# One attention head's order of work: five groups of value products made two, score and maximum tiles singly and in turn

## The chip, the cores and the metric

The kernel runs on one core of a Trainium2 chip. The metric is device time in microseconds of one execution, inputs and outputs in the chip's memory. A core has a matrix engine (TensorE, in the profile PE, its weight loads PEld), a vector engine (VectorE, DVE), a scalar engine (ScalarE, ACT), a general one (GpSimd, POOL) and DMA queues, here issued by SyncE (SP). Each engine runs its own instructions in order and waits for the others by semaphores only.

## The reference, cut to what matters

Four batches of 1024 tokens with 128 channels pass a linear attention block and then a second block, in which nearly all the time goes. It is causal softmax attention of eight heads of width 64, whose values and outputs go through one expert per token and head:

```
q = (x @ w_q).reshape(b, n, HEADS, DIM_HEAD); k likewise          # n = 1024, 8 heads, width 64
gates = sigmoid(x @ w_gate); sel = argmax(gates)                   # one of 8 experts
values = einsum('bhne,ehdk,bnd->bhnk', gm, value_experts, x)
sim = where(causal_mask, -max, einsum('bhid,bhjd->bhij', q * SCALE, k))
out = einsum('bhij,bhjk->bhik', softmax(sim), values)
out = einsum('bhne,ehkd,bhnk->bhnd', gm, output_experts, out).sum(over heads)
```

## The kernel before

A loop over the batches (`Fori`, the last one unrolled) holds these stages on TensorE: projections and expert values, then the eight heads, then the output experts (L1185) with the linear attention of the next batch between. The change touches the eight heads alone. All engines walk through the heads h = 0 to 7 in loops of their own.

Work of one head on each engine, tiles of 128 rows, T = 8:

- **TensorE** has four kinds of work. Maximum tiles of head h+1 (`max_tile`, L1030): a first, cheap set of scores, 128 queries by up to 1024 keys, of which only the row maxima are used; each tile ends with a bfloat16 product that adds the causal mask (L1037). Score tiles of head h (`score_tile`, L1064): two products per span (upper and lower parts of the keys), with the mask product L1073 behind. The row (`max_row`, L1045): a transpose of the eight columns of maxima. Values of head h-1 (`av_tile`, L1087): probabilities times values for query tile i, fp32, each product in two halves of 64 columns of the array, 36 x 4 = 144 matmul records a head; i = 0, 1, 2 are 24 records, i = 3 is 16, i = 4 is 20, i = 5 is 24, i = 6, 7 are 60.
- The order of these is a tuple written by hand, `HEAD_ORDER` (L38), read in the loop at L1135. `FIRST_ORDER` serves h = 0. In `max_tiles` and `score_tiles` all tiles named together come first and then their masks together, so ("max", (2, 3)) is two tiles and a pair of masks. Maximum tiles exist for h+1 from 3 to 7 in this stage, so for h = 2 to 6.
- Score tile n (key tile `KEY_ORDER[n]` = 0, 4, 1, 5, 2, 6, 3, 7; 1024, 512, 896, 384, 768, 256, 640, 128 columns) waits for the exponential of tile n-2 (`prob_ready`), whose PSUM banks it takes. The first also waits for the lower keys, for `q_hm_ready` and for the row of maxima in place (`maxrow_in`). Maximum tile n (query tile `MAX_ORDER[n]` = 4, 0, 5, 1, 6, 2, 7, 3; 640, 128, 768, 256, 896, 384, 1024, 512 columns) waits for the reduction of tile n-2 (`max_ready`). `av_tile` with i = 0 or 4 waits until DVE has emptied the bank of the same half for the head before (`o_ready`, L1082).
- **ScalarE** (L552 to 565): for each score tile the exponential into `p_sb` (L559); after tiles 1, 3 and 5 one of three copies of `upper_parts(h + 2, ...)`, which round queries and keys of head h+2 (L518, L520, L522). Before the first exponential it waits for the values of head h-2.
- **VectorE** (L788 to 809): the maxima of head h+1 (L729), `upper_queries(h + 1)` (L749, the profile's CAST), `lower_queries(h + 2)` (L742), `heads_out(h - 1, 0)` and `(h - 1, 1)` (L779, L781, L782: reciprocal of the sums, times the gate, times the products; it frees banks 6 and 7), and `max_row(h + 1)` (L736: the negated maxima, which SyncE then sends into `q_hm` by a DMA, L360).
- **GpSimd** (L404, `lower_keys`): the lower parts of the keys of head h+2, once the last score tile of head h is done.

Of the kernel before, what the change touches and what calls it, by code (L numbers as in the profile page):

```python
# [14 lines left out]
T = N // 128  # L15
LH = 16
LD = C // LH
H, K, E = 8, 64, 8
# [17 lines left out]


HEAD_ORDER = (  # L38
    ("max", (0, 1)), ("values", (0, 1, 2)), ("score", (0,)), ("max", (2, 3)), ("score", (1,)), ("values", (3,)),
    ("score", (2, 3)), ("max", (4, 5)), ("values", (4,)), ("score", (4, 5)), ("max", (6, 7)), ("values", (5,)),  # L40
    ("score", (6, 7)), ("row", ()), ("values", (6, 7)),
# [2 lines left out]
FIRST_ORDER = (  # L44
    ("score", (0,)), ("score", (1,)), ("max", (0, 1)), ("score", (2,)), ("max", (2, 3)), ("score", (3,)),
    ("max", (4, 5)), ("score", (4, 5)), ("max", (6, 7)), ("score", (6, 7)),
)
# [15 lines left out]
def adaln_block(nc, x, w_qk_t, b_q, b_k, lepe_w, lepe_b, w_q, w_k, w_gate, v_exp, o_exp, c_t, w_mod, consts, out):  # L63
# [4 lines left out]
    with ctx:  # L68
# [16 lines left out]
        def own(h):  # L85

            return slice(K * (h % 2), K * (h % 2) + K)
# [374 lines left out]
        def _(act):  # L462
# [48 lines left out]
            def batch(last):  # L511
                def upper_parts(h, step):

                    q, k = qk[own(h), 0, h // 2, :], qk[own(h), 1, h // 2, :]
                    if step == 0:
                        if h >= 3:
                            act.wait_ge(score_ps, upto(score_ps, T * (h - 2)))
                        nc.scalar.activation(q_hl[own(h), h % 3, :], q, ACT.Copy).then_inc(q_hi_ready, 1)  # L518
                    elif step == 1:
                        nc.scalar.activation(k_hh[own(h), h % 3, :], k, ACT.Copy).then_inc(k_hi_ready, 1)  # L520
                    else:
                        nc.scalar.activation(k_hh[other(h), h % 3, :], k, ACT.Copy).then_inc(k_hh_ready, 1)  # L522

                def projected(t):

                    act.wait_ge(proj_ps, upto(proj_ps, t + 1))
                    nc.scalar.activation(qk[:, t % 2, t // 2, :], proj_slot(t), ACT.Copy).then_inc(proj_ready, 1)  # L527

                projected(0)
                projected(1)  # L530
                act.wait_ge(proj_ready, upto(proj_ready, 2))
                upper_parts(0, 0)
                act.wait_ge(top_ready, upto(top_ready, 1))
                nc.scalar.activation(gate[:], top[:], ACT.Exp, scale=-1.0).then_inc(topexp_ready, 1)
                upper_parts(0, 1)
                upper_parts(0, 2)
                act.wait_ge(out_stored, upto(out_stored, 0))
                for n, (t, e) in enumerate(VALUE_ORDER):
                    if e == 0:

                        act.wait_ge(val_ps, upto(val_ps, n + 1))
                        nc.scalar.activation(v_sb[:, t, :, 0:K], tiles(value_slot(n), K), ACT.Copy).then_inc(val_first, 1)  # L542
                    if n in PROJECTED:
                        projected(PROJECTED[n])
                    if n in (10, 12, 14):
                        upper_parts(1, n // 2 - 5)
                    if n in (40, 42, 44):
                        act.wait_ge(proj_ready, upto(proj_ready, 4))
                        upper_parts(2, n // 2 - 20)
                act.wait_ge(proj_ready, upto(proj_ready, 2 * HP))  # L550
                act.wait_ge(x1_kept, upto(x1_kept, 1))
                for h in range(H):  # L552
                    if h >= 2:
                        act.wait_ge(av_ps, upto(av_ps, 2 * (h - 1)))
                    for n, j in enumerate(KEY_ORDER):
                        act.wait_ge(score_ps, upto(score_ps, T * h + n + 1))
                        slot, off = score_slot(j)
                        src = slot[:, 128 * j - off:N - off]
                        nc.scalar.activation(p_sb[:, h % 2, P_AT[j]:P_AT[j + 1]], src, ACT.Exp,  # L559
                                             scale=SCALE).then_inc(prob_ready, 1)  # L560
                        if n in (1, 3, 5) and 3 <= h + 2 < H:
                            upper_parts(h + 2, n // 2)
                        if h == H - 1 and n == 1:
                            act.wait_ge(selT_ps, upto(selT_ps, 1))
                            nc.scalar.activation(selT[:], bank(0, 2)[0:H], ACT.Copy).then_inc(selT_ready, 1)

                for what in (copied, 0), modulated, h_natural, exp_keys, (copied, 1), exp_queries, (copied, 2), \
                        (copied, 3), modulated_2:
                    if isinstance(what, tuple):
                        what[0](what[1])  # L570
                    elif not last:
                        upto.ahead = 1
                        what()
                        upto.ahead = 0
                act.wait_ge(z_used, upto(z_used, HP * E))
                act.wait_ge(gb_ready, upto(gb_ready, 1))
                nc.scalar.activation(yT, bank(0, 2), ACT.Copy, scale=gb_sb[:]).then_inc(yT_ready, 1)
                upto.next_batch()
# [22 lines left out]
        def _(dve):  # L601
# [108 lines left out]
            def batch(b, last):  # L710
# [14 lines left out]
                def maxima(h, ns):  # L725
                    for n in ns:
                        t = MAX_ORDER[n]
                        dve.wait_ge(max_ps, upto(max_ps, T * h + n + 1))
                        v.tensor_reduce(m8[:, h % 2, t:t + 1], max_slot(h, t)[:, 0:128 * (t + 1)], AX.X,  # L729
                                        ALU.max).then_inc(max_ready, 1)  # L730
# [56 lines left out]
                maxima(2, range(T))  # L787
                for h in range(1, H):  # L788
                    if 3 <= h + 1 < H:
                        maxima(h + 1, range(4))  # L790
                    if h + 1 < H:
                        upper_queries(h + 1)
                    if h + 2 < H:
                        lower_queries(h + 2)
                    if 3 <= h + 1 < H:
                        maxima(h + 1, (4, 5))
                    if h == H - 1:
                        v.tensor_copy(gb_sb[:], modb[:, MOD_GB:MOD_GB + 1]).then_inc(gb_ready, 1)
                        dve.wait_ge(gb_ready, upto(gb_ready, 1))
                        if not last:  # L800
                            upto.ahead = 1
                            first_norm(b + 1)
                            upto.ahead = 0
                    heads_out(h - 1, 0)
                    if 3 <= h + 1 < H:
                        maxima(h + 1, (6, 7))
                    if h + 1 < H:
                        max_row(h + 1)
                    heads_out(h - 1, 1)
                if not last:  # L810
# [96 lines left out]
        def _(pe):  # L907
# [99 lines left out]
            def batch(last_batch):  # L1007
# [32 lines left out]
                def max_row(h):  # L1040
                    pe.wait_ge(max_ready, upto(max_ready, T * (h + 1)))
                    if h == 1:
                        pe.wait_ge(maxrow_in, upto(maxrow_in, 16))
                        pe.wait_ge(proj_ready, upto(proj_ready, 2 * HP))
                    nc.tensor.transpose(row_slot(h), m8[:, h % 2, :], ident).then_inc(maxrow_ps, 1)  # L1045
# [79 lines left out]
                for h in range(H):  # L1125
                    if h == 1:
                        pe.wait_ge(val_ready, upto(val_ready, T))
                        pe.wait_ge(mask_ready, upto(mask_ready, 1))
                        pe.wait_ge(maxrow_ready, upto(maxrow_ready, 2))
                    if h == H - 1:  # L1130

                        pe.wait_ge(max_ready, upto(max_ready, T * H))
                        pe.wait_ge(maxrow_ready, upto(maxrow_ready, H))
                        transpose_tiles(0, lambda t: sel[:, t * H:(t + 1) * H], selT_ps, width=H)
                    for what, ns in HEAD_ORDER if h else FIRST_ORDER:  # L1135
                        if what == "max" and (h == 0 or 3 <= h + 1 < H):
                            max_tiles(h + 1 if h else 2, ns)
                        if what == "row" and h + 1 < H:
                            max_row(h + 1)
                        if what == "score":  # L1140
                            score_tiles(h, ns)
                        if what == "values" and h >= 1:
                            for n in ns:
                                av_tile(h - 1, n)
# [151 lines left out]
```

## Time and profile before

| | us |
|---|---|
| median of three runs | 1055.04 |
| lowest, highest | 1053.67, 1055.64 |
| the profiled execution | 1055.64 |
| its span in the trace | 1053.8 |

The page gives TensorE 1003.8 us busy (95% of the span), VectorE 714.3 (68%), ScalarE 374.0 (35%), GpSimd 153.5 (15%). The mean granted clock of TensorE is 0.99 of full speed. The steady heads h = 2 to 6 repeat every 13.8 us, in each of the four batches. A reader looks first at which engine has no idle time in this stage, and then, for each wait of that engine, at what would come last if instructions were put elsewhere.

### The profile page before, as it was taken

What the parts mean: (1) busy time and instruction counts of PE and PEld (TensorE: products, weight loads), DVE (VectorE), ACT (ScalarE), POOL (GpSimd) and SP (SyncE); (2) the same over time, 40 slices, a digit from 0 to 9 for tenths busy, and PEclk for the clock granted to TensorE, in tenths of its full rate; (3) what the DMA queues carried; (4) which work ended last, traced back from release to release, by engine and by line L of the source; (5) the groups of instructions that cost most, each with busy time, mean ns of one, the idle gap of its engine ahead of it and who ended that gap; (6) DMA issues with size and microseconds to landing.
All of it is one profiled execution on the core that took longest, in us unless ns stands there. A gap on an engine that the chain in (4) does not pass through costs nothing.

```text
span 1053.8 us, 23079 instructions
## 1 busy us (share of the span) xinstructions
PE 1003.8 (95%) x8640; PEld 709.2 (67%) x8640; DVE 714.3 (68%) x1244; ACT 374.0 (35%) x486; POOL 153.5 (15%) x94
## 2 busy tenths in 40 slices
PE   6499899999999999999999989999999998999997
PEld 4377688875557768886546767888555776887643
DVE  4679856656768966645786886666666897664563
ACT  3252265432043246632114316554202424554100
POOL 2601411000000231110000131110001022110000
PEclk9699999999999999999999999999999999999999
DMA  9300000000200000000020000000011000000000
GB/s 247 109 1 1 2 2 2 3 2 1 100 22 2 1 2 2 2 3 2 0 100 23 1 1 2 2 2 3 1 59 42 1 1 2 2 2 2 2 0 21
DMA packets 15408, 20.46 MB, mean 19 GB/s; under 512 B 1345, under 2 KB 14018, under 8 KB 14658
## 3 DMA queue, kind: packets, MB, share of 16 engines
q1 hardware_dynamic: 15154, 18.54, 5.9%
q8 instruction: 77, 1.26, 0.5%
q10 hardware_dynamic: 144, 0.39, 0.1%
q14 instruction: 33, 0.27, 0.1%
HBM read 14.60 MB, written 4.19 MB: 18 GB/s over the span
## 4 chain that ended last, share of the span: by engine, by line
PE 86%; DVE 4%; issue 4%; ACT 3%; POOL 1%; DMA 1%; DVEq 0%; ACTq 0%; SPq 0%; POOLq 0%
PE PS L1185 21%; PE PS L1064 15%; PE PS L1087 13%; PE PS L1030 7%; PE PS L1112 5%; PE PS L1114 5%; PE PS L1113 5%; PE PS L915 4%; PE PS L1003 3%; PE PS L1037 1%; PE PS L1073 1%; DVE v_sb L761 1%; DVE m L729 1%; POOL v_lo L392 1%; ACT p_sb L559 1%
## 5 line engine op out<-in xcount | busy, mean ns | idle before, releaser
L559 ACT ACTIVATE p_sb<-PS 128x1024 f32<-128x1024 f32 (+7 forms) x256 | 155.3, 648 | 237.2 <-PE PS L1073 236.6
L1185 PE MATMUL PS<-qk,o_w 128*128 128x512 f32 x512 | 229.9, 598 | 0.2 <-DVE o_sb L782 0.2
L729 DVE TENSOR_REDUCE m<-PS 128x1 f32<-128x640 f32 (+7 forms) x256 | 183.6, 748 | 66.1 <-PE PS L1037 65.9
L828 DVE SCALAR_TENSOR_TENSOR qk<-PS,qk 128x1024 f32<-128x1024 f32 x128 | 149.4, 1215 | 38.0 <-PE PS L1159 37.1
L1185 PEld LDWEIGHTS PS<-qk,o_w 128*128 128x128 f32 x512 | 94.3, 191 | 108.1 <-issue 103.1
L1087 PE MATMUL PS<-v_sb,p_sb 128*64 128x65 f32 x4608 | 166.7, 225 | 0.0
L761 DVE COPY_PREDICATED v_sb<-p_sb,PS 128x512 f32<-128x512 uint32 x224 | 153.5, 734 | 12.5 <-PE PS L1114 12.2
L1087 PEld LDWEIGHTS PS<-v_sb,p_sb 128*64 128x64 f32 x4608 | 146.2, 138 | 16.8 <-issue 2.4
L1064 PE MATMUL PS<-q_hl,k_hh 128*128 128x512 f32 (+3 forms) x384 | 126.4, 383 | 9.9 <-DVE v_sb L761 5.6
L404 POOL TENSOR_TENSOR k_l<-qk,k_hh 64x1024 fp32r<-64x1024 f32 x32 | 75.9, 2373 | 234.1 <-PE PS L1073 232.8
L1112 PE MATMUL PS<-v_hi,h_hi 128*128 128x512 f32 x256 | 107.8, 421 | 1.3 <-ACT v_sb L542 1.1
L1064 PE MATMUL PS<-q_hm,k_l 128*128 128x512 f32 (+3 forms) x384 | 107.6, 346 | 0.0
L1030 PE MATMUL PS<-k_hh,q_hl 128*128 128x512 f32 (+3 forms) x384 | 103.0, 362 | 2.1 <-DVE m L729 2.1
L1114 PE MATMUL PS<-v_hi,p_rounded 128*128 128x512 f32 x256 | 101.2, 395 | 0.0
L1113 PE MATMUL PS<-v_lo,h_hi 128*128 128x512 f32 x256 | 100.7, 393 | 0.0
L1064 PEld LDWEIGHTS PS<-q_hm,k_l 128*128 128x128 f32 x384 | 72.4, 189 | 11.3
L1064 PEld LDWEIGHTS PS<-q_hl,k_hh 128*128 128x128 f32 x384 | 62.5, 189 | 20.9 <-issue 9.8
L1030 PEld LDWEIGHTS PS<-k_hh,q_hl 128*128 128x128 f32 x384 | 64.9, 190 | 13.9 <-DVE m L729 4.0
L422 POOL TENSOR_TENSOR v_sb<-v_sb,gate 128x512 f32<-128x512 f32 x32 | 41.1, 1296 | 222.0 <-DVE v_sb L761 222.0
L527 ACT ACTIVATE qk<-PS 128x1024 f32<-128x1024 f32 x32 | 32.9, 1027 | 87.4 <-PE PS L1003 87.4
L509 ACT ACTIVATE qk<-PS 128x1024 f32<-128x1024 f32 x16 | 16.3, 1021 | 128.4 <-PE PS L915 128.4
L779 DVE RECIPROCAL rden<-PS 128x4 f32<-128x4 f32 x64 | 11.4, 178 | 71.1 <-PE PS L1087 71.1
(145 smaller groups left out, 1031.5 us busy)
## 6 DMA issues: line engine op xcount, KB each, us to landing
v_lo<-v_lower SPq DMA_DIRECT2D x3, 2048.0 KB, 7.8
x_sb<-x SPq DMA_DIRECT2D x4, 512.0 KB, 4.7
qk<-v_exp SPq DMA_DIRECT2D x1, 2048.0 KB, 10.7
o_w<-o_exp SPq DMA_DIRECT2D x4, 512.0 KB, 13.7
v_lower<-v_lo SPq DMA_DIRECT2D x1, 2048.0 KB, 6.2
out<-v_sb SPq DMA_DIRECT2D x4, 512.0 KB, 3.3
qk<-consts SPq DMA_DIRECT2D x1, 640.0 KB, 10.0
q_hm<-mrow SPq DMA_DIRECT2D x32, 4.0 KB
```

Of the source, the lines that this page charges most:

```text
L404: nc.gpsimd.tensor_tensor(k_l1[own(h), h % 2, :], qk[own(h), 1, h // 2, :], k_hh[own(h), h % 3, :].bitcast(f32), ALU.subtract).then_inc(k_ ...
L559: nc.scalar.activation(p_sb[:, h % 2, P_AT[j]:P_AT[j + 1]], src, ACT.Exp, scale=SCALE).then_inc(prob_ready, 1)
L729: v.tensor_reduce(m8[:, h % 2, t:t + 1], max_slot(h, t)[:, 0:128 * (t + 1)], AX.X, ALU.max).then_inc(max_ready, 1)
L761: v.copy_predicated(v_sb[:, t, :, 0:K], pick, tiles(value_slot(n), K)).then_inc(val_picked, 1)
L828: v.scalar_tensor_tensor(z[:, n % Z_SLOTS, :], bank(4, 2), float(e), oT[:, p % 2, :], ALU.is_equal, ALU.mult).then_inc(z_ready, 1)
L1030: mm(dst[:, at:to], q, k_hh[:, h % 3, at:to], start=True, stop=True)
L1064: mm(dst[:, at - off:to - off], k[:, j * 128:(j + 1) * 128], q[:, at:to], start=start, stop=True, skip_group_check=not start)
L1087: last = mm(dst[q:q + 64], p_sb[:, h % 2, at + q:at + q + 64], v_sb[:, j, h, :], start=j == 0, stop=j == i)
L1112: mm(value_slot(n), hi, v_hi[:, e, :], start=True, stop=False)
L1113: mm(value_slot(n), hi, v_lo[:, e, :], start=False, stop=False)
L1114: mm(value_slot(n), lo, v_hi[:, e, :], start=False, stop=True).then_inc(val_ps, 1)
L1185: last = mm(bank(i), o_w[:, n, :], z[:, n % Z_SLOTS, i * 512:(i + 1) * 512], start=n == 0, stop=n == HP * E - 1)
```

## The change

Three loops over the heads are put in another order; no instruction is added or taken away. `HEAD_ORDER` becomes a new list for h = 2 to 6; the old one, now `NARROW_ORDER`, stays for h = 1 and h = 7. In the new list the values of head h-1 stand in two groups, (0, 1, 2) at the start, behind (6, 7) of the head before without anything between, and (3, 4, 5) near the end; the maximum and score tiles alternate singly, apart from maximum tiles 1 and 2, which stay a pair. ScalarE does the first two copies of `upper_parts(h + 2)` ahead of the first exponential of the head and the third behind tile 3, for h = 1 to 5. VectorE does all eight maxima first, then `lower_queries`, `max_row`, `heads_out(h - 1, 0)`, `upper_queries` and `heads_out(h - 1, 1)`, for h = 2 to 6.

```diff
--- before.py
+++ after.py
@@ -36,6 +36,11 @@
 
 
 HEAD_ORDER = (
+    ("values", (0, 1, 2)), ("max", (0,)), ("score", (0,)), ("max", (1, 2)), ("score", (1,)), ("max", (3,)),
+    ("score", (2,)), ("max", (4,)), ("score", (3,)), ("max", (5,)), ("score", (4,)), ("max", (6,)), ("score", (5,)),
+    ("max", (7,)), ("score", (6,)), ("values", (3, 4, 5)), ("score", (7,)), ("row", ()), ("values", (6, 7)),
+)
+NARROW_ORDER = (
     ("max", (0, 1)), ("values", (0, 1, 2)), ("score", (0,)), ("max", (2, 3)), ("score", (1,)), ("values", (3,)),
     ("score", (2, 3)), ("max", (4, 5)), ("values", (4,)), ("score", (4, 5)), ("max", (6, 7)), ("values", (5,)),
     ("score", (6, 7)), ("row", ()), ("values", (6, 7)),
@@ -553,13 +558,16 @@
                     if h >= 2:
                         act.wait_ge(av_ps, upto(av_ps, 2 * (h - 1)))
                     for n, j in enumerate(KEY_ORDER):
+                        if n == 0 and 3 <= h + 2 < H:
+                            upper_parts(h + 2, 0)
+                            upper_parts(h + 2, 1)
                         act.wait_ge(score_ps, upto(score_ps, T * h + n + 1))
                         slot, off = score_slot(j)
                         src = slot[:, 128 * j - off:N - off]
                         nc.scalar.activation(p_sb[:, h % 2, P_AT[j]:P_AT[j + 1]], src, ACT.Exp,
                                              scale=SCALE).then_inc(prob_ready, 1)
-                        if n in (1, 3, 5) and 3 <= h + 2 < H:
-                            upper_parts(h + 2, n // 2)
+                        if n == 3 and 3 <= h + 2 < H:
+                            upper_parts(h + 2, 2)
                         if h == H - 1 and n == 1:
                             act.wait_ge(selT_ps, upto(selT_ps, 1))
                             nc.scalar.activation(selT[:], bank(0, 2)[0:H], ACT.Copy).then_inc(selT_ready, 1)
@@ -787,13 +795,13 @@
                 maxima(2, range(T))
                 for h in range(1, H):
                     if 3 <= h + 1 < H:
-                        maxima(h + 1, range(4))
-                    if h + 1 < H:
+                        maxima(h + 1, range(T))
+                    elif h + 1 < H:
                         upper_queries(h + 1)
                     if h + 2 < H:
                         lower_queries(h + 2)
                     if 3 <= h + 1 < H:
-                        maxima(h + 1, (4, 5))
+                        max_row(h + 1)
                     if h == H - 1:
                         v.tensor_copy(gb_sb[:], modb[:, MOD_GB:MOD_GB + 1]).then_inc(gb_ready, 1)
                         dve.wait_ge(gb_ready, upto(gb_ready, 1))
@@ -803,8 +811,8 @@
                             upto.ahead = 0
                     heads_out(h - 1, 0)
                     if 3 <= h + 1 < H:
-                        maxima(h + 1, (6, 7))
-                    if h + 1 < H:
+                        upper_queries(h + 1)
+                    elif h + 1 < H:
                         max_row(h + 1)
                     heads_out(h - 1, 1)
                 if not last:
@@ -1132,7 +1140,7 @@
                         pe.wait_ge(max_ready, upto(max_ready, T * H))
                         pe.wait_ge(maxrow_ready, upto(maxrow_ready, H))
                         transpose_tiles(0, lambda t: sel[:, t * H:(t + 1) * H], selT_ps, width=H)
-                    for what, ns in HEAD_ORDER if h else FIRST_ORDER:
+                    for what, ns in HEAD_ORDER if 2 <= h < H - 1 else NARROW_ORDER if h else FIRST_ORDER:
                         if what == "max" and (h == 0 or 3 <= h + 1 < H):
                             max_tiles(h + 1 if h else 2, ns)
                         if what == "row" and h + 1 < H:
```

## Rows read from the trace of the kernel before

**Rows 1.** The page, part 1: busy time, share of the span and instructions.

```profile
PE 1003.8 (95%) x8640; PEld 709.2 (67%) x8640; DVE 714.3 (68%) x1244; ACT 374.0 (35%) x486; POOL 153.5 (15%) x94
```

**Rows 2.** Busy time of each engine in 25 us of steady heads, then clock and DMA.

```profile
400.00:425.00 25.00, 25.00 (x373) 20.35 (x373) 16.28 (x32) 13.64 (x21) 4.73 (x2) 1.00 0.01 2
```

**Rows 3.** Timeline, TensorE, one steady head: start us, us, engine, line, operation, count.

```profile
418.67 0.27 PE L1045 MATMUL PS<-cst,m 128*8 128x128 f32 x1
418.87 1.97 PE L1087 MATMUL PS<-v_sb,p_sb 128*64 128x65 f32 x60
420.77 0.67 PE L1030 MATMUL PS<-k_hh,q_hl 128*128 128x512 f32 x3
421.28 0.28 PE L1037 MATMUL PS<-causal_b,ident_b 128*128 128x128 bf16 x2
421.50 0.92 PE L1087 MATMUL PS<-v_sb,p_sb 128*64 128x65 f32 x24
422.35 0.74 PE L1064 MATMUL PS<-q_hl,k_hh 128*128 128x512 f32 x2
422.93 0.63 PE L1064 MATMUL PS<-q_hm,k_l 128*128 128x512 f32 x2
423.40 0.23 PE L1073 MATMUL PS<-causal_tb,ident_b 128*128 128x128 bf16 x1
423.44 0.71 PE L1030 MATMUL PS<-k_hh,q_hl 128*128 128x512 f32 x3
423.99 0.28 PE L1037 MATMUL PS<-causal_b,ident_b 128*128 128x128 bf16 x2
424.09 0.47 PE L1064 MATMUL PS<-q_hl,k_hh 128*128 128x512 f32 x1
...
424.64 0.23 PE L1073 MATMUL PS<-causal_tb,ident_b 128*128 128x128 bf16 x1
...
432.48 0.27 PE L1045 MATMUL PS<-cst,m 128*8 128x128 f32 x1
```

**Rows 4.** Timeline of the same head: GpSimd, VectorE and one exponential of ScalarE.

```profile
418.99 2.37 POOL L404 TENSOR_TENSOR k_l<-qk,k_hh 64x1024 fp32r<-64x1024 f32 x1 [11.43 <-PE PS L1073]
419.07 0.28 DVE L736 TENSOR_SCALAR mrow<-PS 8x128 fp32r<-8x128 f32 x1 [0.47 <-PE PS L1045]
...
421.11 0.28 DVE L781 TENSOR_TENSOR rden<-rden,gate 128x4 f32<-128x4 f32 x1
...
421.42 0.42 DVE L782 TENSOR_TENSOR o_sb<-PS,rden 128x256 f32<-128x256 f32 x1
...
423.67 1.02 ACT L559 ACTIVATE p_sb<-PS 128x1024 f32<-128x1024 f32 x1 [3.98 <-PE PS L1073]
...
425.58 0.69 DVE L749 CAST q_hm<-q_hl 64x1024 fp32r<-64x1024 f32 x1
...
429.34 0.17 DVE L779 RECIPROCAL rden<-PS 128x4 f32<-128x4 f32 x1
...
429.55 0.17 DVE L781 TENSOR_TENSOR rden<-rden,gate 128x4 f32<-128x4 f32 x1
```

**Rows 5.** Timeline of head 1 of the same batch, its first 4 us.

```profile
381.58 0.87 ACT L559 ACTIVATE p_sb<-PS 128x640 f32<-128x640 f32 x2 [1.07 <-PE PS L1073]
381.76 2.37 POOL L404 TENSOR_TENSOR k_l<-qk,k_hh 64x1024 fp32r<-64x1024 f32 x1 [5.11 <-PE PS L1073]
382.27 2.41 DVE L749 CAST q_hm<-q_hl 64x1024 fp32r<-64x1024 f32 x1
...
385.16 0.68 PE L1064 MATMUL PS<-q_hl,k_hh 128*128 128x384 f32 x2
385.60 1.06 ACT L518 ACTIVATE q_hl<-qk 64x1024 fp32r<-64x1024 f32 x1
```

**Rows 6.** Groups by line and shape, ScalarE: busy us, mean ns of one.

```profile
L559 ACT ACTIVATE p_sb<-PS 128x768 f32<-128x768 f32 x32 | 26.0, 812 | 25.4 <-PE PS L1073 25.3
...
L559 ACT ACTIVATE p_sb<-PS 128x384 f32<-128x384 f32 x32 | 15.5, 485 | 0.8 <-PE PS L1073 0.8
```

## Prediction

> **What bounds the kernel now.** I read the page's busy times first, then the busy times by stretch, then the timeline of one steady head. TensorE is busy 95% of the span and without any idle time in the steady heads [rows 1, 2]. A head repeats from one row transpose (L1045) to the next, 418.67 to 432.48, so 13.81 us [rows 3]. The reader is to see that the starts of TensorE's rows follow each other without a gap: a head costs what its stream of products costs, and it can only become shorter if the stream packs better, and longer if something is late. VectorE, ScalarE and GpSimd all have slack here [rows 2], but an engine with slack can still be late at one place.
>
> I call R the start of the row transpose of a head and count from it.
>
> **Stream, the part that gains.** Group of values: 60 records take 418.87 to 420.77 = 1.90 us, 24 take 421.50 to 422.35 = 0.85 [rows 3]. The slope is 1.05 / 36 = 0.029 us a record, so each group has a fixed 0.15 us. Entering one from a pair of masks takes 0.22 (421.28 to 421.50), while a pair of masks to another product takes 0.10 (423.99 to 424.09): 0.12 more. The two 512-column products behind a group take 0.58 (422.35 to 422.93), behind masks 0.55 (424.09 to 424.64), undisturbed 0.47 (422.93 to 423.40) [rows 3]: 0.03 more. A group thus costs 0.30 us over its records. Five a head become two: 3 x 0.30 = 0.90 us saved.
>
> Masks: a single mask costs 0.04 (423.40 to 423.44), 0.08 in the next products (0.55 against 0.47) and 0.01 in the one before: 0.13. A pair costs 0.10 + 0.08 + 0.01 = 0.19. Two singles for one pair are 0.07 to 0.08 more. A head has four pairs of maximum and three pairs of score masks before and one pair after: six are split, 0.46 us. The net is 0.44 us saved in each head with h = 2 to 6. No row shows a single mask behind 128 or 256 columns in this stage, so I hold 0.30 to 0.60 possible. Over 5 heads: 2.20 us a batch, 8.8 us in four batches.
>
> **ScalarE, head 1.** Tiles keep the old order there, but two copies of 1.06 us now stand ahead of the first exponential. The last exponentials of head 0 end at 381.58 + 0.87 = 382.45; two copies end at 384.59, the 1024-column exponential of 1.02 at about 385.65, and score tile 2, which waits for it and started at 385.16, starts at 385.70 [rows 4, 5]. TensorE is 0.54 us late, and ScalarE sets the pace of that head later on, so nothing is won back: 0.54 a batch.
>
> **ScalarE, heads 2 to 5.** The two copies wait for the values of head h-2 (end about R + 2.1) and are done at R + 4.3; the first score tile, below, is not done before. They are free, also under both rivals, where it ends at about R + 4.3. The third copy now stands between exponentials 3 and 4. From the mask of score tile 3: 0.27 to the exponential (423.40 to 423.67, rows of the same kind) [rows 3, 4], 0.485, copy 1.06, exponential 0.81 [rows 5, 6], some 0.05 for the semaphore (my estimate, dependent VectorE rows lie 0.03 apart [rows 4]): 2.68. TensorE gets to score tile 6, which waits for it, after 3968 columns (maximum 5, score 4, maximum 6, score 5, maximum 7) at 0.235 a 512 = 1.82, five starts behind masks at 0.08 and six masks at 0.04: 2.47. So it waits 0.2 us in four heads a batch: 0.8. With the copy as short or tiles slower by 0.1 it is 0.1 to 0.3.
>
> **VectorE, the part that loses.** Before, `heads_out(h-1, 0)` ran in the middle of the head, far from GpSimd's copy. Now it stands behind `max_row`, and that is just where GpSimd works: its `lower_keys` starts behind the last score tile, at 418.99 = R + 0.32, and ends at R + 2.69 [rows 4]. The negated row stays where it was, 0.40 to 0.68 behind R, so the DMA behind it on SP moves nowhere. Then the reciprocal (0.17) and the small product L781, 4 elements a partition, rden times gate, which is ready at R + 0.91.
>
> What does L781 cost beside GpSimd? Alone it takes 0.17, in the row after R 0.28, and this row ends at 421.39 against GpSimd's 421.36 [rows 4]; 20 of its 64 runs are like this one, all meeting the last 0.26 us of GpSimd's copy. It looks like a wait for GpSimd's end. The same is seen at full length in head 1: the CAST began 0.51 behind GpSimd's start and took 2.41 instead of 0.69; it ended at 384.68, which is 0.55 behind GpSimd's end at 384.13 [rows 4, 5]. Both follow one law: such an operation ends at GpSimd's end plus its own time less 0.14. The bounds for L781 at its new place are 0.28 (the most it has been seen to take) and 1.8 us. I take the long one, since the CAST row is the nearest in where it meets the copy, and the L781 row ends with the copy.
>
> The Trainium skill, SBUF — State Buffer, section "SBUF: two separate sides", states that VectorE operations in a 2-port mode, or with two SBUF inputs against a GpSimd operation that reads SBUF, and GpSimd's own share a pair of ports as an exclusive lock, held for the whole instruction. By its letter each loser would pay its full own time behind the copy, 0.14 more than these rows, and the sum would be 16 x 0.14 = 2.3 us higher.
>
> So L781 ends at R + 2.71, the product L782 (0.42) at R + 3.17, and TensorE may write bank 6 from R + 3.22. Who waits: `av_tile` with i = 0 of the next head, which since the two groups have met comes at R + 0.20 + 1.75 = R + 1.95 (60 records without the fixed part), and all of TensorE behind it. That is 1.27 us of idle TensorE. In the old order the group (3) stood a whole half head between. On VectorE, `upper_queries` (0.69) follows at R + 3.9, when GpSimd is done, ahead of the first score tile at R + 4.5; `heads_out(h-1, 1)` ends at about R + 4.75, the first reduction (0.81) at about R + 5.6, and maximum tile 2, which needs it, comes at about R + 5.75. These hide in TensorE's new wait. The row of maxima was in place within 3.68 us of R before (422.35 less 418.67, no idle) [rows 3], the score tile now comes at R + 4.5. `lower_queries` moves in front of the row but has over 2 us there.
>
> GpSimd's copy falls there for h = 2 to 5: four waits a batch, 4 x 1.27 = 5.08 us. In head 6 there is no copy of keys, so no wait.
>
> **Sum.** A batch: -2.20 + 0.54 + 0.80 + 5.08 = +4.22 us; four: +16.9. The profiled execution took 1055.64 (span 1053.8 and 1.8 around), so 1072.5; against the median of 1055.04 that is 1071.9. What follows the heads is bound by TensorE and only shifts. Stream terms move it by 3 us either way, the third copy by 1.6, the wait by 1.5.
>
> **Rival A: only the long operation waits.** If L781 takes 0.28 also early in the copy, heads_out(0) ends at R + 1.65 and no value tile waits. The CAST then meets the copy and ends at 2.69 + 0.55 = R + 3.24, about when the first score tile is due (R + 3.27, late by under 0.1). `heads_out(h-1, 1)` ends at R + 4.1, the reduction at R + 4.85, but maximum tile 2 is due at R + 4.48: in all 0.46 us a head. A batch: -2.20 + 0.54 + 0.80 + 1.84 = +0.98; 1055.04 + 3.9 = 1058.9. For it: no row shows L781 early in a copy, and it is tiny. Against: its end tied to GpSimd's.
>
> **Rival B: nobody waits for GpSimd.** If the ties in the rows are chance or VectorE comes first, the first reduction is in time, and -2.20 + 0.54 + 0.80 = -0.86 a batch is left: 1055.04 - 3.4 = 1051.6, faster. It decides if L781 ends before R + 1.45 and the CAST before about R + 2.8. Against it: the CAST at 2.41, four of 32 like it.
>
> **Rival C: the packing gain fails.** If each single tile costs 0.15 us more than I take, the 0.44 is gone, and the forecast's wait comes on top: 1071.9 + 8.8 = 1080.7. Every transition in my sum but the small-column ones has a row, so this is unlikely.
>
> **How the numbers follow.** Forecast 0.80, A 0.08, B 0.07, C 0.05. The range 1066.5 to 1077.0 is the forecast's with its bounds (0.80); the rest is left out. A run can tell about 0.2% (2.1 us) from no change: faster is B, 0.07; slower is the forecast, C and most of A, whose 3.9 us lies near that edge, 0.90; same 0.03.
>
> **What the profile will show.** Right if TensorE idles some 1.27 us before the first L1087 behind the row in heads 3 to 6, released by L782; if L781 lasts about 1.8 us there, ending with GpSimd's L404; if steady heads repeat every 14.8 to 14.9 us and head 6 is shorter; if L1087's idle time sums to some 20 us. Wrong if L781 stays at 0.28, or if idle time stands before L1030 or L1064 instead (A), or if the head falls to 13.6 us or less (B).

## The result and the profile after

The changed kernel takes 1070.04 us (median of four runs, 1068.59 to 1071.41) against 1055.34 us (1053.67 to 1055.92): 1.0145 times the time before, 95% interval 1.0127 to 1.0164. It is slower by 14.7 us; 16.9 us were forecast. The trace of its profiled execution spans 1068.8 us against 1053.8, at the same mean granted clock of 0.99.

The page of the changed kernel, parts 1 and 5 (L1095 is L1087 of before, L790 is L782, L789 is L781):

```profile
PE 1001.0 (94%) x8640; PEld 697.1 (65%) x8640; DVE 742.4 (69%) x1244; ACT 377.5 (35%) x486; POOL 153.3 (14%) x94
...
L1095 PE MATMUL PS<-v_sb,p_sb 128*64 128x65 f32 x4608 | 157.3, 224 | 16.7 <-DVE o_sb L790 16.7
```

The same group of products on the page of the kernel before:

```profile
L1087 PE MATMUL PS<-v_sb,p_sb 128*64 128x65 f32 x4608 | 166.7, 225 | 0.0
```

TensorE is busy 2.8 us less than in [rows 1], in a span 15 us longer. Its value products had no idle time before them; now it is 16.7 us, all of it released by VectorE's o_sb. VectorE is busy 28 us more with the same 1244 instructions, so some of them got longer. The same stretch as in [rows 2], busy time by engine:

```profile
400.00:425.00 25.00, 23.90 (x327) 18.17 (x327) 17.77 (x29) 14.39 (x21) 2.87 (x2) 1.00 0.01 2
```

The timeline of the changed kernel around one row transpose (L1053, so R = 424.16), all engines, weight loads and some other lines left out ("..."); it answers to [rows 3, 4]:

```profile
424.16 0.27 PE L1053 MATMUL PS<-cst,m 128*8 128x128 f32 x1
...
424.36 1.97 PE L1095 MATMUL PS<-v_sb,p_sb 128*64 128x65 f32 x60
...
424.48 2.36 POOL L409 TENSOR_TENSOR k_l<-qk,k_hh 64x1024 fp32r<-64x1024 f32 x1 [12.26 <-PE PS L1081]
424.56 0.28 DVE L744 TENSOR_SCALAR mrow<-PS 8x128 fp32r<-8x128 f32 x1 [1.00 <-PE PS L1053]
424.76 0.16 DVE L787 RECIPROCAL rden<-PS 128x4 f32<-128x4 f32 x1
...
424.96 1.90 DVE L789 TENSOR_TENSOR rden<-rden,gate 128x4 f32<-128x4 f32 x1
...
426.90 0.42 DVE L790 TENSOR_TENSOR o_sb<-PS,rden 128x256 f32<-128x256 f32 x1
427.24 0.68 DVE L757 CAST q_hm<-q_hl 64x1024 fp32r<-64x1024 f32 x1
427.38 0.92 PE L1095 MATMUL PS<-v_sb,p_sb 128*64 128x65 f32 x24 [1.05 <-DVE o_sb L790]
...
428.66 0.70 PE L1072 MATMUL PS<-q_hl,k_hh 128*128 128x512 f32 x2
```

L789 (L781 of before), a product of four elements a partition, takes 1.90 us where it took 0.17 in its old place (429.55 in [rows 4]), and ends at 426.86, 0.02 behind GpSimd's copy (426.84). Over 16 heads the 1.73 us make 27.7, about what VectorE is busier. L790 follows, and TensorE takes up its values at 427.38 = R + 3.22; the forecast had R + 2.71, 3.17 and 3.22. The next value record was due at R + 1.95, behind the 60 of (6, 7), and came 1.27 us later (the profile counts 1.05 us of it as idle, from the modelled end of the last record, 426.33). This wait stands in heads 3 to 6 of each of the four batches, 16 in all, at 1.26 to 1.27 us: 20.3 us.

The rows of the transposes give the heads: a head is counted from the transpose of the head before to its own. Before they were 13.8 us apart; now, in the second batch (timeline of the changed kernel, TensorE; 424.16 stands above):

```profile
395.93 0.27 PE L1053 MATMUL PS<-cst,m 128*8 128x128 f32 x1
...
409.55 0.27 PE L1053 MATMUL PS<-cst,m 128*8 128x128 f32 x1
...
439.02 0.27 PE L1053 MATMUL PS<-cst,m 128*8 128x128 f32 x1
...
453.64 0.27 PE L1053 MATMUL PS<-cst,m 128*8 128x128 f32 x1
```

Head 2 takes 13.62 us, less than before, since the first wait stands behind the row of head 2. Head 3 takes 14.61 (409.55 to 424.16), head 4 14.86, head 5 14.62, and head 6 (not shown) 14.76, or 14.62 to 14.64 in the last two batches.

### The profile page after: what moved, and what is told of

It reads as the page before. It is cut to its first block, busy times and chain, and to the rows that moved or that the text cites. A ratio compares the mean times of both kernels' runs of the same rounds, so it can differ in the third digit from the quotient of the medians.

```text
span 1068.8 us, 23055 instructions
## 1 busy us (share of the span) xinstructions
PE 1001.0 (94%) x8640; PEld 697.1 (65%) x8640; DVE 742.4 (69%) x1244; ACT 377.5 (35%) x486; POOL 153.3 (14%) x94
## 3 DMA queue, kind: packets, MB, share of 16 engines
q8 instruction: 77, 1.26, 0.5%
## 4 chain that ended last, share of the span: by engine, by line
PE 81%; DVE 8%; issue 5%; ACT 4%; POOL 1%; DVEq 0%; DMA 0%; ACTq 0%; POOLq 0%
PE PS L1193 21%; PE PS L1072 14%; PE PS L1095 10%; PE PS L1038 7%; PE PS L1120 5%; PE PS L1122 5%; PE PS L1121 5%; PE PS L923 4%; PE PS L1011 3%; DVE rden L789 3%; ACT p_sb L567 2%; PE PS L1081 1%; PE PS L1045 1%; DVE v_sb L769 1%; DVE m L737 1%
## 5 line engine op out<-in xcount | busy, mean ns | idle before, releaser
L567 ACT ACTIVATE p_sb<-PS 128x1024 f32<-128x1024 f32 (+7 forms) x256 | 160.6, 650 | 221.5 <-PE PS L1081 218.7
L1095 PE MATMUL PS<-v_sb,p_sb 128*64 128x65 f32 x4608 | 157.3, 224 | 16.7 <-DVE o_sb L790 16.7
L1095 PEld LDWEIGHTS PS<-v_sb,p_sb 128*64 128x64 f32 x4608 | 143.0, 138 | 30.4 <-DVE o_sb L790 20.3
L1072 PE MATMUL PS<-q_hl,k_hh 128*128 128x512 f32 (+3 forms) x384 | 130.2, 393 | 10.6 <-DVE v_sb L769 5.6
L1038 PE MATMUL PS<-k_hh,q_hl 128*128 128x512 f32 (+3 forms) x384 | 117.8, 376 | 2.1 <-DVE m L737 2.1
L409 POOL TENSOR_TENSOR k_l<-qk,k_hh 64x1024 fp32r<-64x1024 f32 x32 | 75.7, 2367 | 245.1 <-PE PS L1081 243.9
L1072 PE MATMUL PS<-q_hm,k_l 128*128 128x512 f32 (+3 forms) x384 | 110.3, 346 | 0.0
L1120 PEld LDWEIGHTS PS<-v_hi,h_hi 128*128 128x128 f32 x256 | 48.8, 191 | 10.6 <-ACT v_sb L547 2.5
```

What stands on the lines that cost most here:

```text
L409: nc.gpsimd.tensor_tensor(k_l1[own(h), h % 2, :], qk[own(h), 1, h // 2, :], k_hh[own(h), h % 3, :].bitcast(f32), ALU.subtract).then_inc(k_ ...
L1038: mm(dst[:, at:to], q, k_hh[:, h % 3, at:to], start=True, stop=True)
L1072: mm(dst[:, at - off:to - off], k[:, j * 128:(j + 1) * 128], q[:, at:to], start=start, stop=True, skip_group_check=not start)
L1095: last = mm(dst[q:q + 64], p_sb[:, h % 2, at + q:at + q + 64], v_sb[:, j, h, :], start=j == 0, stop=j == i)
L1120: mm(value_slot(n), hi, v_hi[:, e, :], start=True, stop=False)
```

## The experiments

There are two theories to tell apart. The forecast's: L789 and what follows wait for GpSimd's copy, and only VectorE's order made that so. The rivals: it is late or slow for another cause, or the new list of tiles is itself at fault (C). All times below are medians beside runs of the kernel before on the same chip (1055.2 to 1056.0 us).

**e1, the suspected cause taken away.**

```diff
-                nc.gpsimd.tensor_tensor(k_l1[own(h), h % 2, :], qk[own(h), 1, h // 2, :],
-                                        k_hh[own(h), h % 3, :].bitcast(f32), ALU.subtract).then_inc(k_lo_ready, 1)
+                w = 64 if h >= 4 else N
+                nc.gpsimd.tensor_tensor(k_l1[own(h), h % 2, 0:w], qk[own(h), 1, h // 2, 0:w],
+                                        k_hh[own(h), h % 3, 0:w].bitcast(f32), ALU.subtract).then_inc(k_lo_ready, 1)
```

> The changed kernel, in which GpSimd's copy of the lower keys of heads 4 to 7 takes 64 columns in place of 1024 (the rest of those lower keys is left out). Theory (the product rden times gate of VectorE, L789, waits for the end of GpSimd's copy, and TensorE's values behind it): each of the 16 waits of 1.27 us before L1095 goes, so 1070.0 - 16 x 1.27 = 1049.7 us, L789 at 0.17 us everywhere, idle before L1095 near 0. Rival (the operation is late for its place in VectorE's own order, or slow for another reason than GpSimd): 1068 to 1070 us, the waits stay.

Measured: 1049.54 us, 0.9954 of before (0.9939 to 0.9970). No idle time is left before the values, and heads 3, 5 and 6 take 13.33 or 13.34 us. Timeline of e1 at the same place:

```profile
403.35 0.32 POOL L410 TENSOR_TENSOR k_l<-qk,k_hh 64x64 fp32r<-64x64 f32 x1 [11.26 <-PE PS L1082]
...
403.83 0.17 DVE L790 TENSOR_TENSOR rden<-rden,gate 128x4 f32<-128x4 f32 x1
```

VectorE's order is unchanged, only GpSimd's operation is shorter, and the product is back at 0.17 us. That refutes the rival.

**e2, half of it.** The same edit with `w = 512`.

> The changed kernel, in which GpSimd's copy of the lower keys of heads 4 to 7 takes 512 of 1024 columns (the rest is left out). Theory: the copy takes about 1.2 us and ends at R + 1.52 (R: start of the row transpose), L789 ends 0.02 behind it, L790 at R + 1.99, TensorE may go on at R + 2.04 where it is due at R + 1.95: a wait of about 0.1 in place of 1.27 us, 1070.0 - 16 x 1.17 = 1051.3 us; L789 takes about 0.75 us. Rival (the lock is not held for the whole operation, or its length does not matter): L789 at 1.9 us or at 0.3 us, 1070 or below 1050 us.

Measured: 1052.47 us, 0.9973 (0.9960 to 0.9986). Timeline of e2 (row transpose at 403.91):

```profile
404.23 1.27 POOL L410 TENSOR_TENSOR k_l<-qk,k_hh 64x512 fp32r<-64x512 f32 x1 [11.25 <-PE PS L1082]
...
404.71 0.81 DVE L790 TENSOR_TENSOR rden<-rden,gate 128x4 f32<-128x4 f32 x1
405.56 0.42 DVE L791 TENSOR_TENSOR o_sb<-PS,rden 128x256 f32<-128x256 f32 x1
```

The product ends at 405.52, again 0.02 behind the copy's end (405.50). Copy lengths of 1.27 and 2.36 us give 0.81 and 1.90 us for the same product: its end is tied to the copy's end. In e1, where the copy of 0.32 us is over (403.67) before the product starts, it takes 0.17. The copy is 0.07 longer than I took, and so is the wait that is left: o_sb ends at R + 2.07 in place of 1.99. In 16 places that is 1.1 us, and the time is 1.2 us over the expected.

**e3, the first output ahead of the row.** VectorE's order alone:

```diff
-                    if 3 <= h + 1 < H:
-                        max_row(h + 1)
 ...
                     heads_out(h - 1, 0)
+                    if h + 1 < H:
+                        max_row(h + 1)
                     if 3 <= h + 1 < H:
                         upper_queries(h + 1)
-                    elif h + 1 < H:
-                        max_row(h + 1)
                     heads_out(h - 1, 1)
```

> The changed kernel with VectorE's first heads_out of a head put ahead of the negated row (max_row), upper_queries left behind it. Theory: L789 is done long before GpSimd starts, the 1.27 us before L1095 go; but the CAST now meets the copy, ends 0.55 us behind it at R + 3.24, and the first reduction of the next head ends at R + 4.8 where maximum tile 2 is due at R + 4.5: about 0.4 us before L1038 and 0.05 before L1072 in four heads a batch, 1049.7 + 16 x 0.45 = 1057 us. Rival (only L789's place matters, the CAST costs nothing): 1050 us.

Measured: 1056.62 us, 1.0019 (1.0004 to 1.0034). Timeline of e3, with the row transpose at 404.85:

```profile
404.23 0.17 DVE L789 TENSOR_TENSOR rden<-rden,gate 128x4 f32<-128x4 f32 x1
...
405.18 2.36 POOL L409 TENSOR_TENSOR k_l<-qk,k_hh 64x1024 fp32r<-64x1024 f32 x1 [11.23 <-PE PS L1079]
...
405.56 2.53 DVE L757 CAST q_hm<-q_hl 64x1024 fp32r<-64x1024 f32 x1
```

This is rival A's world made on purpose: the product is free, the CAST waits 2.53 us and ends 0.55 us behind the copy (408.09 against 407.54), as in [rows 5]. Maximum tile 2 starts some 0.25 to 0.39 us late and the score tile before it 0.05, and heads 3 and 4 take 13.86 and 14.01 us in this batch. All that the new list of tiles gains in these heads is lost again, and the kernel is 1.5 us slower than the one before.

**e4, both ahead of the row.** As e3, with `upper_queries(h + 1)` in front of `heads_out(h - 1, 0)`.

> The changed kernel with upper_queries and the first heads_out both ahead of the negated row on VectorE. Theory: nothing that meets GpSimd's copy is waited for by TensorE; the stream's saving is left: about 1049.7 us, steady heads at 13.4 to 13.6 us, idle before L1095 and L1038 as in the kernel before. Rival (the list of tiles, not VectorE's order, makes the changed kernel slow): above 1060 us.

Measured: 1049.25 us, 0.9944 (0.9923 to 0.9966). Heads 3 to 6 take 13.34, 13.60, 13.34 and 13.33 us. Timeline of e4, VectorE and GpSimd, with the row transpose at 416.05:

```profile
416.30 0.17 DVE L789 TENSOR_TENSOR rden<-rden,gate 128x4 f32<-128x4 f32 x1
...
416.38 2.37 POOL L409 TENSOR_TENSOR k_l<-qk,k_hh 64x1024 fp32r<-64x1024 f32 x1 [10.97 <-PE PS L1079]
```

The list of tiles is not at fault: with VectorE's work ahead of the copy, the changed kernel is 6 us faster than the one before. It is a narrow escape: in two heads of each batch, as here, the product is issued only 0.08 to 0.09 us ahead of the copy.

**e5, the control.** The edit of e1 in the kernel before.

> Control: the kernel before, in which GpSimd's copy of the lower keys of heads 4 to 7 takes 64 columns in place of 1024 (the rest is left out). Theory: in the old order nobody on TensorE's path waits for the copy, so 1055.3 us as before, within 1 us; L781 at 0.17 where it was 0.28. Rival (the copy costs the heads time in general): 1050 us or less.

Measured: 1055.70 us, 1.0004 (0.9992 to 1.0017). In the old order the length of the copy costs TensorE nothing that can be measured. In the trace the product L781 takes 0.17 us in the 16 places where the copy is short and it took 0.27 or 0.28 before, so the longer row of [rows 4] was a wait for the copy too.

**e6, ScalarE's order alone, in the kernel before.**

```diff
                     for n, j in enumerate(KEY_ORDER):
+                        if n == 0 and 3 <= h + 2 < H:
+                            upper_parts(h + 2, 0)
+                            upper_parts(h + 2, 1)
                         act.wait_ge(score_ps, upto(score_ps, T * h + n + 1))
 ...
-                        if n in (1, 3, 5) and 3 <= h + 2 < H:
-                            upper_parts(h + 2, n // 2)
+                        if n == 3 and 3 <= h + 2 < H:
+                            upper_parts(h + 2, 2)
```

> The kernel before with ScalarE's order of the changed kernel alone (two copies of upper_parts ahead of a head's first exponential, the third behind tile 3). The prediction's price: 0.54 us in head 1, nothing in the others, whose score tile 4 comes late enough: 4 x 0.54 = 2.2 us, 1057.5 us. Rival, from the trace of the changed kernel (from the row of head 1 to that of head 2 25.09 to 25.13 us against 24.81 to 24.97): 0.12 to 0.31 us a batch, part is won back at score tile 6: 1055.9 to 1056.5 us.

Measured: 1057.03 us, 1.0009 (0.9994 to 1.0024), about 1 us more; the interval (-0.6 to +2.5 us) holds both prices. The trace does. TensorE's waits for ScalarE's exponentials (total us, times, longest):

```profile
PE PS L1067 <- ACT p_sb L562: 4.5, 16, 0.5
```

Before they were 3.4 us in 12 waits. From the last row transpose ahead of the heads to the one in head 1 it is 25.10 to 25.12 us, against 24.81 to 24.97 before. Score tile 2 starts 0.43 us late, which is a fourth wait in each batch, but 0.12 us is won back at score tile 6, where TensorE had waited before. That makes 0.31. The rest of the difference stood there already: in two batches of the kernel before, the first score tile of head 1 came 0.15 us later than in the others. All heads from 2 on keep their 13.80 us.

**e7, the same in the good order.** As e4, with ScalarE's old order in head 1.

> The changed kernel with upper_queries and the first heads_out ahead of the negated row, and ScalarE's old order in head 1. Against the same without the last: 0.12 to 0.31 us less a batch by the trace, 0.54 by the prediction: 1048.5 to 1049.2, or 1047.5 us.

Measured: 1048.92 us, 0.9938 (0.9923 to 0.9953): 0.3 us less than e4, less than the spread of either. In the trace that stretch is 24.78 to 24.96 us again, so the 0.12 to 0.3 a batch is what this part costs by the traces; the times alone don't show it.

**e8, the third copy later.** As e7, and:

```diff
-                        if n == 3 and 4 <= h + 2 < H:
+                        if n == 5 and 4 <= h + 2 < H:
                             upper_parts(h + 2, 2)
```

> As the one before, with the third copy of upper_parts behind exponential 5 in heads 2 to 5 in place of behind exponential 3. Theory: the wait of 0.25 us before score tile 6, seen in two heads of each batch of the changed kernel, goes: 8 x 0.25 = 2 us less, 1046.5 to 1047.2 us, and TensorE has no idle time in heads 2 to 6. Rival (the copy behind exponential 5 makes the exponentials of the last two tiles late for the values or the next head): no gain, or 1 to 2 us more.

Measured: 1065.16 us, 1.0108 (1.0083 to 1.0134), 16 us slower in place of 2 faster. The wait before score tile 6 did go: heads 2, 4 and 6 take 13.33 to 13.38 us. But heads 3 and 5 take 15.44 to 15.6 us, and one of them 17.04. Timeline of e8 at the transposes 405.82 and 422.86:

```profile
406.14 2.35 POOL L409 TENSOR_TENSOR k_l<-qk,k_hh 64x1024 fp32r<-64x1024 f32 x1 [10.99 <-PE PS L1081]
...
406.19 2.33 DVE L791 TENSOR_TENSOR rden<-rden,gate 128x4 f32<-128x4 f32 x1
...
408.90 0.27 DVE L746 TENSOR_SCALAR mrow<-PS 8x128 fp32r<-8x128 f32 x1
...
423.10 0.17 DVE L791 TENSOR_TENSOR rden<-rden,gate 128x4 f32<-128x4 f32 x1
...
423.18 2.37 POOL L409 TENSOR_TENSOR k_l<-qk,k_hh 64x1024 fp32r<-64x1024 f32 x1 [14.69 <-PE PS L1081]
```

Without the 0.25 us of waiting TensorE is earlier at the row of heads 2 and 4, VectorE has less time before it, and the product, issued 0.22 to 0.23 us ahead of the copy in e7, now meets its very start. Issued 0.04 us behind the copy's start it takes 2.33 us; issued 0.09 us ahead it takes 0.17 (0.05 and 0.08 by the rounded lines). The lost race costs more here, as the negated row stands behind it: L746 comes at R + 3.08 in place of 0.78, so the DMA is late as well: of the 2.1 us that such a head takes longer, 1.26 stand before the values and 0.85 before the first score tile. TensorE's waits in e8 (total us, times, longest):

```profile
PE PS L1095 <- DVE o_sb L792: 8.3, 8, 1.0
...
PE PS L1072 <- DMA q_hm<-mrow: 5.3, 8, 0.8
```

The head of 17.04 us, which is the one in the timeline above (405.82 to 422.86), has a second cause: behind its waits the granted clock of TensorE fell. The other seven heads with these waits kept full speed. A stretch of e8 with its busy times; the third figure from the end is the granted clock:

```profile
411.20:414.80 3.60, 3.60 (x12) 2.48 (x12) 0.75 (x3) 1.02 (x1) 0.00 (x0) 0.53 0.02 5
```

The mean of 0.53 of full speed says that nearly all of this stretch ran at the lower level, 1.2 GHz, and the head is 1.6 us longer than its fellows. My expectation for this run had looked only at ScalarE.

**e9, out of reach of the copy.** As e8, with `upper_queries` back in the gap behind the first four maxima:

```diff
-                        maxima(h + 1, range(T))
-                    elif h + 1 < H:
+                        maxima(h + 1, range(4))
+                    if h + 1 < H:
                         upper_queries(h + 1)
+                    if 3 <= h + 1 < H:
+                        maxima(h + 1, range(4, T))
                     if h + 2 < H:
                         lower_queries(h + 2)
-                    if 3 <= h + 1 < H:
-                        upper_queries(h + 1)
```

> As e8, with upper_queries back behind the first four maxima on VectorE, so that the first heads_out comes 0.7 us earlier. Theory (in e8 the product L789 was issued 0.04 us behind the start of GpSimd's copy in two heads of a batch and waited 2.33 us for its end, in the other two it was ahead of it by 0.09 us and did not wait): now it is issued 0.5 us ahead of the copy and never waits; all steady heads at 13.33 to 13.36 us, and e7's time less 8 x 0.26 = 2.1 us: 1046 to 1047.5 us. Rival (the third copy behind exponential 5 is what made e8 slow, through the maxima or the exponentials): 1060 us or more, the waits stay.

Measured: 1046.14 us, 0.9919 (0.9900 to 0.9938): 9 us faster than the kernel before and some 24 faster than the changed one. Timeline of e9, TensorE's transposes, and then VectorE and GpSimd around the first of them:

```profile
402.53 0.27 PE L1053 MATMUL PS<-cst,m 128*8 128x128 f32 x1
...
415.87 0.27 PE L1053 MATMUL PS<-cst,m 128*8 128x128 f32 x1
...
429.20 0.27 PE L1053 MATMUL PS<-cst,m 128*8 128x128 f32 x1
...
442.53 0.27 PE L1053 MATMUL PS<-cst,m 128*8 128x128 f32 x1
```

```profile
402.17 0.17 DVE L791 TENSOR_TENSOR rden<-rden,gate 128x4 f32<-128x4 f32 x1
...
402.85 2.36 POOL L409 TENSOR_TENSOR k_l<-qk,k_hh 64x1024 fp32r<-64x1024 f32 x1 [10.97 <-PE PS L1081]
```

Every head with h = 2 to 6 takes 13.33 to 13.36 us. The product is issued 0.68 us ahead of the copy.

**e10, one part alone, in the kernel before.** In heads 2 to 6 `heads_out(h - 1, 0)` moves from before `maxima(h + 1, (6, 7))` to behind `max_row(h + 1)`; nothing else changes.

> The kernel before with one thing changed: in heads 2 to 6 VectorE does the first heads_out behind the negated row in place of before the last two maxima. Theory: L781 now waits for GpSimd's copy (about 1.8 to 1.9 us), bank 6 is free at R + 3.22, and the values (0, 1, 2), due at R + 0.20 + 1.90 + 0.73 = R + 2.83 in the old list, wait about 0.4 us in four heads a batch: 16 x 0.4 = 6.4 us, 1061.5 to 1063 us (the first reduction of the next head comes late too and may add up to 0.1 us a head). Rival (the wait needs the new list of tiles): 1055 to 1056 us.

Measured: 1060.17 us, 1.0046 (1.0028 to 1.0064). Timeline of e10:

```profile
420.79 2.37 POOL L404 TENSOR_TENSOR k_l<-qk,k_hh 64x1024 fp32r<-64x1024 f32 x1 [11.83 <-PE PS L1076]
...
421.27 1.91 DVE L781 TENSOR_TENSOR rden<-rden,gate 128x4 f32<-128x4 f32 x1
...
423.69 0.92 PE L1090 MATMUL PS<-v_sb,p_sb 128*64 128x65 f32 x24 [0.33 <-DVE o_sb L782]
```

Heads 3 to 6 take 14.20 us against 13.80, the expected 0.4. The time is 5.0 us over the kernel before and so below the expected 1061.5 to 1063; the 16 x 0.4 = 6.4 us lie within the interval (+3.0 to +6.8 us). So the wait needs neither the new list nor ScalarE's order. The new list makes it dearer, as the values (0, 1, 2) are due 0.88 us earlier there: 1.27 in place of 0.4.

## Why the prediction was right, and where it was off

The wait that was forecast is there, where it was forecast and at its size, and it decides the time. Three terms of the sum and two of the signs in the profile were off.

- **The wait for GpSimd** was right in mechanism, place and size: 1.27 us forecast, 1.26 to 1.27 measured, 16 times, shown by e1, e2 and e10. The bound that I took, from the CAST of head 1 and not from the 0.28 us that L781 had cost so far, was the right one. By the letter of the Trainium skill (SBUF — State Buffer, "SBUF: two separate sides") a loser would pay its full own time behind the copy; the product ends 0.02 us behind it, the CAST 0.55 with 0.69 of its own (e3), so the measured law stands and the 2.3 us more that this reading gave are not there. The rule of the Trainium skill (the same section) that whoever starts first has the pair for the whole instruction fits e8, with 0.04 and 0.09 us on either side of the copy's start, and GpSimd's L422 (last section), which waits for VectorE. It does not fit GpSimd's L387 (also there), in which the small product ran in 0.17 us.
- **The stream's gain** was 0.44 us a head; it is 0.46 to 0.47 (13.80 or 13.81 to 13.34, e9). Rival C fell.
- **The third copy, the step that was mis-sized.** I had 0.2 us in 16 heads, 3.2 us. Measured are 0.25 to 0.26 us in 8 heads, 2.1 us. ScalarE's timeline in the changed kernel shows both kinds:

```profile
432.35 1.50 ACT L567 ACTIVATE p_sb<-PS 128x896 f32<-128x896 f32 x2 [0.58 <-PE PS L1081]
...
433.87 1.06 ACT L527 ACTIVATE k_hh<-qk 64x1024 fp32r<-64x1024 f32 x1
...
434.95 1.09 ACT L567 ACTIVATE p_sb<-PS 128x768 f32<-128x768 f32 x2
...
447.24 1.50 ACT L567 ACTIVATE p_sb<-PS 128x896 f32<-128x896 f32 x2 [0.59 <-PE PS L1081]
448.63 1.04 ACT L527 ACTIVATE k_hh<-qk 64x1024 fp32r<-64x1024 f32 x1
449.57 1.14 ACT L567 ACTIVATE p_sb<-PS 128x768 f32<-128x768 f32 x2
```

  In head 4 the copy starts 0.02 behind the exponential before it and the next one 0.02 behind the copy. In head 5 each starts 0.1 us before the other's end, and nothing is late. I had added durations end to end in all of them.
- **ScalarE in head 1, mis-sized too.** 0.54 us a batch was the sum, 0.12 to 0.31 is measured. "Nothing is won back" was the failing sentence: score tile 2 is 0.43 late where 0.54 was forecast, and 0.12 of it is won back at score tile 6 (e6). Over four batches 0.9 us in place of 2.2.
- **The sum.** 16 x 1.27 = 20.3, less 20 x 0.47 = 9.4, plus 8 x 0.26 = 2.1, plus 0.9: 13.9 us, where 14.7 were measured. From the last row transpose ahead of the heads to that of head 6 the four batches of the profiled executions differ by 14.4 us, of which 0.3 are two heads 6 with 0.13 us more than the rest, in the value products behind the wait; why is open. What is left is within the spread of the runs. Of the forecast's 16.9 us, 2.4 were too much in the two terms above and 0.6 in the stream.
- **The profile's signs.** "Steady heads repeat every 14.8 to 14.9 us and head 6 is shorter" failed: only head 4 does, heads 3 and 5 take 14.6, and head 6, at 14.62 to 14.76, is not shorter than they. The reason is the third copy, which was held to be late in all of heads 2 to 5 and is late in 2 and 4 alone. The idle time before L1095 is 16.7 us by the page, not some 20, as the page counts 1.05 us of each 1.27.
- **Rival A** would have given 1058.9; e3, which makes its conditions by hand, took 1056.6; its heads lose 0.4 to 0.5 us there, 0.46 in rival A's sum. **Rival B** would have given 1051.6; e1, where GpSimd's copy is out of the way, took 1049.5. Both are below their sums by about the two mis-sized terms.

## What to carry to other kernels

A small instruction moved to where another engine runs a long one can cost the long one's time: read where the engines that share something start and end, and put what TensorE waits for outside that stretch. A row in which such an instruction ends together with the other engine's can be a wait, even where it is only 0.1 us long, as it was here (e5). And a saving of 0.25 us on the bounding engine moved a product by as much into a wait of over 2 us (e8): before taking a wait away, look at how much room the next race has.

## What the runs showed of the hardware

- VectorE's product with two inputs in SBUF, and its copy of 64 x 1024 from fp32 to fp32r, end at GpSimd's end plus their own time less 0.14 us when they are issued behind the start of GpSimd's subtraction of two SBUF tensors (L404, L409): the product of 0.17 us took 1.90, 0.81 and 2.33 us, the copy of 0.69 took 2.53. Issued 0.08 us ahead of it the product runs at full speed, and the subtraction keeps its 2.37 us.
- GpSimd waits in the same way when VectorE is first. In the kernel before, its product L422 takes 1.04 us alone, and 2.08 when VectorE's subtraction started 0.05 us ahead of it: it ends 0.91 behind VectorE, its own time less 0.13.

```profile
342.31 1.22 DVE L742 TENSOR_TENSOR q_hl<-qk,q_hl 64x1024 fp32r<-64x1024 f32 x1
...
342.36 2.08 POOL L422 TENSOR_TENSOR v_sb<-v_sb,gate 128x512 f32<-128x512 f32 x1 [13.35 <-DVE v_sb L761]
```

- Not every GpSimd operation holds VectorE up. The product L781 takes 0.17 us inside GpSimd's L387, a power of 8 elements a partition with both inputs in SBUF. GpSimd's spans in the profile are rough, but the product lies 0.3 us inside at its start and 1.1 us at its end. What sets this operation apart wasn't tried. In the kernel before:

```profile
466.40 1.64 POOL L387 TENSOR_TENSOR rstd<-ve,half_sb 128x8 f32<-128x8 f32 x1 [17.44 <-DVE ve L623]
...
466.74 0.17 DVE L781 TENSOR_TENSOR rden<-rden,gate 128x4 f32<-128x4 f32 x1
```

- A reciprocal that reads PSUM isn't held up: in the changed kernel L787 takes 0.16 us at 424.76, 0.28 us behind the copy's start.
- ScalarE overlaps neighbouring instructions by 0.1 us in some pairs and leaves 0.02 us in others, at the same shapes. Around the third copy the gaps stand in heads 2 and 4 and the overlaps in heads 3 and 5. The half of the partitions that it writes alternates in the same way; whether that is the cause wasn't tried.
